# One table of powers for both directions of a state-space mixer, made during the first macaron half

### Which function is being tuned?

```python
x = x + 0.5 * _L0_ffn_ref(_layernorm(x), ...)      # two layers: attention in windows, then a * gelu(g) @ w2
x = x + _L0_attn_ref(_layernorm(x), ...)           # the mixer
x = x + 0.5 * _L0_ffn_ref(_layernorm(x), ...)

# the mixer, for channel h, state n, position l
xz = einsum('bld,ed->bel', hidden_states, in_proj_w);  x, z = split(xz, 2, axis=1)
x = silu(conv4(x) + conv_b)                        # depthwise, causal, 4 taps
dtA = dt * (A_re + 1j * A_im);  dB = (exp(dtA) - 1) / A
vand = exp(dtA[:, :, None] * ell)                  # the powers
K = 2 * real(einsum('hn,hnl->hl', C * dB, vand))
y = causal_conv(x, K) + D_skip * x                 # over 1024 positions, by FFT in the reference
out = einsum('bel,de->bld', y * silu(z), out_proj_w)
```

### What was edited?

There is one table `e_t` of plain powers for both directions. VectorE makes it in the first half, from step 22 on (`spread_powers`, `coefficients`, and 24 operations of `table_op`, so many per step as `PIECE_OPS` says), in the place of buffers that attention no longer uses. The power steps start at step 3. The coefficients go into two small tensors: `cb`, with which the K sum is a matmul, and `kab`, which multiplies the scanned states. The reversed table for the states is `e_t` transposed through a ring of four buffers (`vring`); states are made by channel pairs (32 columns) and written out by pairs (32 by 32 blocks). The first half's steps end at 35; the last feed-forward chunk and the mixer's norms are interleaved by hand. 13 buffers hold Toeplitz matrices in the place of 8, and eleven of them can be loaded before the states are done.

```diff
-TV = list(range(16)) + [16 * a for a in range(8)] + [16 * a + 1 for a in range(8)] + [P]
+TV = list(range(16)) + [16 * a for a in range(8)] + [P]
+PIECES = ((0, 0), (0, 1), (0, 2), (1, 1), (1, 2), (0, 3), (1, 0), (1, 3))
+PIECE_OPS = {27: 2, 28: 2, 30: 2, 31: 2, 32: 4, 33: 3, 34: 3, 35: 6}
-TRING = 8
+TRING = 13
+VRING = 4
+SHARED_STEPS = 36
...
+        def steps(m):
+            return range(LAST_STEP + 1 if m else SHARED_STEPS)
...
 # macaron_act, gelus(c)
-                act.activation(spare[:, 1:2], spare[:, 0:1], ACT.Exp)
+                if m == 0 and c == 3:
+                    act.wait_ge(s_pw, POWER_STEPS)
+                    for i in range(2):
+                        act.activation(wf[:, i, :], wf[:, i, :], ACT.Sin).then_inc(s_trig, 1)
+                    act.activation(grow, grow, ACT.Exp).then_inc(s_mag, 1)
+                else:
+                    act.activation(spare[:, 1:2], spare[:, 0:1], ACT.Exp)
...
 # macaron_dve, the end of each step k
-                elif m == 0 and k >= 8 and power < POWER_STEPS:
-                    power_step(dve, power)
-                    power += 1
+                if m == 0:
+                    for _ in range(0 if k < 3 or ups_at(k) is not None else 2 if k < 9 else 1):
+                        if power < POWER_STEPS:
+                            power_step(dve, power)
+                            power += 1
+                    if k == 22:
+                        spread_powers(dve)
+                    elif k == 23:
+                        coefficients(dve, 0)
+                    elif k == 24:
+                        coefficients(dve, 1)
+                    elif k == 26:
+                        coefficients(dve, 2)
+                    for _ in range(PIECE_OPS.get(k, 0)):
+                        table_op(dve, piece)
+                        piece += 1
...
+        def table_op(dve, i):
+            n, op = divmod(i, 3)
+            c, at = PIECES[n]
+            gs = slice(at * GC, (at + 1) * GC)
+            shape = (P, GC, 8, 16)
...
+            if op == 0:
...
+                dve.tensor_tensor(o4, left(0), right(c), ALU.mult)
+            elif op == 1:
+                if n:
+                    dve.wait_ge(s_e, n)
+                dve.tensor_tensor(t4, left(1), right(1 - c), ALU.mult).then_inc(s_eo1, 1)
+            else:
+                dve.wait_ge(s_eo1, n + 1)
+                dve.tensor_tensor(o4, o4, t4, ALU.add if c else ALU.subtract).then_inc(s_e, 1)
...
 # mixer_pe: norms of chunks 0 to 2 (11 to 13), of the last inner chunk (14), of chunk 3 (15)
-            mix_norm_pe(pe)
+            norm_center(pe, 11, bank[2], main(0))
+            norm_center(pe, 12, bank[3], main(1))
...
+            norm_center(pe, 14, OB, hsh)
+            norm_var(pe, 13, bank[0])
+            norm_spread(pe, 11, bank[2])
+            norm_var(pe, 14, OB)
...
+            project_in(0)
+            norm_spread(pe, 14, OB)
+            project_in(1)
+            for f in HB_ORDER:
+                up_block(pe, DEPTH - 1, f)
+            for s in range(GR // 4):
+                for c in range(2):
+                    for j in range(4):
+                        g = 4 * s + j
+                        last = pe.matmul(bank[s // 4][32 * j:32 * j + GC, s % 4 * P:(s % 4 + 1) * P], cb[:, c, g, :],
+                                         e_t[:, c, g, :], start=(c == 0), stop=(c == 1), skip_group_check=True)
+            last.then_inc(s_kk, 1)
+            down_blocks(pe, DEPTH - 1)
+            project_in(2)
...
-            for g in range(GR):
-                last = pe.matmul(bank[7][:, half * P:(half + 1) * P], sel[:, P - GC - GC * j:2 * P - GC - GC * j],
-                                 g_t[:, 0, g, :], start=(j == 0), stop=(j == P // GC - 1), skip_group_check=True)
...
+            def states(n):
+                for j in range(4):
+                    for u in range(GC // 2):
+                        last = pe.matmul(bank[b][32 * u:32 * (u + 1), at:at + 2 * TILES],
+                                         vring[n % VRING][:, j, 32 * u:32 * (u + 1)],
+                                         x_tok[:, g * GC // 2 + u, 0:4:3, :],
+                                         start=True, stop=True, skip_group_check=True)
+                last.then_inc(s_u, 1)
+            for n in range(VUNITS):
+                if n + 2 < VUNITS:
+                    v_transposes(n + 2)
+                states(n)
+                if n % 2 and 10 + n // 2 < 4 * CHUNKS:
+                    project_in(10 + n // 2)
...
 # out of the states, in mixer_pe
-                pe.wait_ge(s_r, 2 * q + 2)
+                pe.wait_ge(s_r, q // 4 + 1)
                 for j in range(4):
                     for c in range(2):
-                        last = pe.matmul(bank[4 + q % 4][:, j * P:(j + 1) * P],
-                                         rbd[:, q % 2, c, j, :, :].rearrange("p h t -> p (h t)"),
-                                         g_t[:, c, 4 * q + j, :], start=False, stop=(c == 1), skip_group_check=True)
+                        for u in range(GC // 2):
+                            h = slice(32 * u, 32 * (u + 1))
+                            last = pe.matmul(bank[4 + q % 4][h, j * P:(j + 1) * P],
+                                             rbd[h, c, 4 * q + j, :, :].rearrange("p h t -> p (h t)"),
+                                             e_t[h, c, 4 * q + j, :], start=False, stop=(c == 1), skip_group_check=True)
...
 # mixer_dve: the scan, then the coefficients
-            for j in range(1, SEQ_TILES):
+            for j in range(1, SEQ_TILES - 1):
                 tt(pa, u5[:, :, :, :, j - 1], wr, ALU.mult)
-                tt(pb[:, 0], u5[:, 1, :, :, j - 1], wi, ALU.mult)
-                link(tt(pb[:, 1], u5[:, 0, :, :, j - 1], wi, ALU.mult))
-                link(tt(u5[:, :, :, :, j], u5[:, :, :, :, j], pa, ALU.add))
-                tt(u5[:, 0, :, :, j], u5[:, 0, :, :, j], pb[:, 0], ALU.subtract)
-                link(tt(u5[:, 1, :, :, j], u5[:, 1, :, :, j], pb[:, 1], ALU.add))
+                link(dve, tt(pb, u5[:, ::-1, :, :, j - 1], wi, ALU.mult))
+                link(dve, tt(u5[:, :, :, :, j], u5[:, :, :, :, j], pa, ALU.add))
+                link(dve, tt(u5[:, :, :, :, j], u5[:, :, :, :, j], pb, ALU.add))
...
 # mixer_sync, before the load of Toeplitz buffer g
                 if g >= TRING:
                     sp.wait_ge(s_tg, g - TRING + 1)
-                elif g % 2 == 0:
-                    sp.wait_ge(s_u, 2 * g + 4)
+                elif g == 6:
+                    sp.wait_ge(s_e, len(PIECES))
+                elif g == 7:
+                    sp.wait_ge(s_fin, LCHUNKS)
+                elif g == 11:
+                    sp.wait_ge(s_u, VUNITS)
```

More of the change, by code:

```diff
@@ L140, in build @@
-        ysb = xs.rearrange("p a b c -> p (a b c)").rearrange("p (h t) -> p h t", t=TILES)
-        x_tok = take(DIN // 2, 4, TILES)
+        take = carver(E_AT, WT_AT)
+        e_t = take(2, GR, P)
+        vring = [take(4, P) for _ in range(VRING)]
+        toep = [take(GC, P) for _ in range(10)]
+        x_tok = take(DIN // 2, 4, TILES)
+        toep.append(arena[:, WT_AT:WT_AT + GC * P].rearrange("p (a b) -> p a b", a=GC))
+        toep = toep[0:6] + toep[10:11] + toep[6:10]
+        toep += [arena[:, V_AT + i * GC * P:V_AT + (i + 1) * GC * P].rearrange("p (a b) -> p a b", a=GC)
+                 for i in range(2)]
@@ L142, in build @@
+        xs = vk.rearrange("p (a b c) -> p a b c", a=2, b=TILES)
+        ysb = vk.rearrange("p (h t) -> p h t", t=TILES)
         zs = [xb, xa]
-        toep = [v_t[:, i % 2, i // 2 * GC:(i // 2 + 1) * GC, :] for i in range(TRING)]
         take = carver(WT_AT, ARENA)
         w_t = take(2, GR, NTV)
-        ust_at = take(2, GR, TILES)
-        ust = ust_at
+        ust = take(2, GR, TILES)
         sh = take(2, GR, TILES)
-        rbd = take(2, 2, 4, GC, TILES)
+        rbd = take(2, GR, 2, TILES)
@@ L150, in build @@
         tmp = sqf
-        yz = rbd.rearrange("p a b c d e -> p (a b c d e)").rearrange("p (a b) -> p a b", a=4)
+        yz = rbd.rearrange("p a b c d -> p (a b c d)").rearrange("p (a b) -> p a b", a=4)
         ipw = take(2 * DIN)
         opw = take(2, D)
-        sel = take(SEL)
+        cb = take(2, GR, GC)
+        kab = take(2, 2, GR)
+        wl = take(2, GR)
+        wi2 = take(2, GR)
         tv = take(NTV)
         blockd = take(GC)
-        early = rbd.rearrange("p a b c d e -> p (a b c d e)")
+        pair = take(2)
@@ L164, in build @@
[L164 to L170, removed]
+        kp = early.rearrange("p (s t) -> p s t", t=P)
+        take = carver(E_AT, XS_AT)
@@ L171, in build @@
+        grow, ph, kk, _ = take(GR * NTV), take(GR * NTV), take(GR * NTV), take(3 * GR * (32 - NTV))
         hs = take(T)
@@ L367, in norm_scale, with inner_norm @@
             dve.tensor_tensor(dst, dst, bk[:, :], ALU.mult).then_inc(s_yn, 1)
+        def inner_norm(m, c):
```

(219 more changed lines are left out.)

401 lines of the change are left out of this document (139 added, 262 removed).

### Where does the old version spend its time?

One profiled execution on the slowest core, in us unless ns is written; L12 is line 12 of the kernel. 1 busy time (PEld: TensorE's weight loads), 2 busy tenths in 40 slices (PEclk: granted clock), 3 DMA queues, 4 the chain that ended last, 5 costly groups with the idle time before them and its releaser, 6 DMA issues. The chain is left out here.

```text
span 973.5 us, 21343 instructions
## 1 busy us (share of the span) xinstructions
PE 867.4 (89%) x8064; PEld 574.8 (59%) x8064; DVE 649.7 (67%) x1198; ACT 597.5 (61%) x1760; POOL 581.5 (60%) x263
## 2 busy tenths in 40 slices
PE   4899999999999986789687786899999999999975
PEld 2576666756666663455565663666666676666642
DVE  3777787877878762399197135886777676687631
ACT  1478877878787763424310122878787787778742
POOL 4978676758667640279940005987667676766600
PEclk9889999999999998769897797999999999999997
DMA  5132311111101010000059931111112111110101
GB/s 191 47 100 80 120 45 34 45 34 34 45 23 45 23 34 11 1 1 1 11 146 286 262 151 33 45 45 34 45 28 51 33 45 34 33 35 23 45 8 47
DMA packets 55113, 57.32 MB, mean 59 GB/s; under 512 B 4666, under 2 KB 40036, under 8 KB 54756
## 3 DMA queue, kind: packets, MB, share of 16 engines
q1 hardware_dynamic: 55012, 55.96, 21.8%
HBM read 27.37 MB, written 3.41 MB: 32 GB/s over the span
## 5 line engine op out<-in xcount | busy, mean ns | idle before, releaser
L877 POOL TENSOR_TENSOR arena<-arena 128x1024 f32<-128x1024 f32 x64 | 151.1, 2361 | 146.0 <-DVE arena L751 145.4
L884 POOL TENSOR_TENSOR rn<-smax,exp_half 128x16 f32<-128x16 f32 x64 | 187.9, 2935 | 17.6 <-DVE smax L790 14.7
L692 ACT ACTIVATE arena<-bank,mx 128x128 f32<-128x128 f32 x512 | 181.1, 405 | 1.8 <-DVE mx L760 1.8
L657 ACT ACTIVATE arena<-bank 128x512 f32<-128x512 f32 x128 | 77.0, 601 | 128.7 <-DVE arena L751 128.4
L356 POOL TENSOR_TENSOR rstd<-vare,exp_half 128x4 f32<-128x4 f32 x28 | 29.0, 1037 | 188.8 <-DVE vare L350 188.8
L892 POOL TENSOR_TENSOR arena<-arena,rn 128x1024 f32<-128x1024 f32 x64 | 127.4, 1991 | 5.0
L692 ACT ACTIVATION_READ_ACCUMULATOR arena<-bank,mx 128x1 f32 x512 | 125.6, 245 | 0.0
L749 DVE TENSOR_TENSOR arena<-bank,arena 128x512 f32<-128x512 f32 x128 | 87.5, 684 | 17.7 <-PE bank L417 16.7
L760 DVE TENSOR_REDUCE mx<-bank 128x4 f32<-128x512 f32 x128 | 82.3, 685 | 21.8 <-PE bank L473 20.5
L772 DVE TENSOR_TENSOR arena<-arena,rsum 128x512 f32<-128x512 f32 x128 | 94.4, 779 | 2.2
L577 PE MATMUL bank<-arena,w 128*128 128x512 f32 (+1 forms) x192 | 90.1, 620 | 1.6 <-DVE arena L367 1.6
(11 more groups left out here) (165 smaller groups left out, 1780.4 us busy)
## 6 DMA issues: line engine op xcount, KB each, us to landing
vmix<-v SPq DMA_DIRECT2D x128, 128.0 KB, 2.3
arena<-kpad SPq DMA_DIRECT2D x32, 512.0 KB, 7.2
arena<-xa SPq DMA_DIRECT2D x32, 128.0 KB, 2.4
arena<-xb SPq DMA_DIRECT2D x32, 128.0 KB, 2.3
arena<-in_wqkv SPq DMA_DIRECT2D x4, 768.0 KB, 7.9
rotd<-arena SPq DMA_DIRECT2D x1, 2048.0 KB, 8.6
arena<-rotd SPq DMA_DIRECT2D x1, 2048.0 KB, 7.8
x_main<-in_x SPq DMA_DIRECT2D x4, 256.0 KB, 4.4
```

The costliest lines, as they stand in the source:

```text
L657: act.activation(sq[t % 2][:, at:at + INNER], bk[:, :], ACT.Square).then_inc(s_to, 1)
L692: last = act.activation(prob[:, r, j, :], SC[r][:, j * P:(j + 1) * P], ACT.Exp, bias=mx[:, 4 * r + j:4 * r + j + 1], accum_out=esum[:, t % ...
L877: pool.tensor_tensor(t1[t % 2], t1[t % 2], t2[t % 2], ALU.add).then_inc(s_add, 1)
L884: pool.tensor_tensor(rn[:, :], smax[:, t % 2, :], exp_half[:, :], ALU.pow).then_inc(s_rn, 1)
```

### How fast was the old version?

| | before |
|---|---|
| median of 3 runs | 977.92 us |
| the profiled execution's own time | 975.63 us |
| its span | 973.5 us |
| TensorE matmul busy | 867.4 us (89%) |
| VectorE busy | 649.7 us (67%) |
| ScalarE busy | 597.5 us (61%) |
| GpSimd busy | 581.5 us (60%) |
| mean granted TensorE clock | 0.946 |

### Did it help?

The kernel now needs 2.9% less time.

The median went from 978.46 us to 948.07 us (four runs each, 946.86 to 949.36 after): ratio 0.9706, 95% interval 0.9671 to 0.9742. The profiled execution took 948.96 us, its span is 947.2 us. The forecast of 951 us is near, but two of its terms were each off by some 16 us and hid one another.

The account below looks back on a forecast made before the run. TensorE was taken to bound the macaron halves, and waits on tables and transfers the mixer. From 977.9 us, minus 32 in the mixer plus 5 in the first half, about 951 us; 8 in 10 between 935 and 968.

Parts of the forecast that it names:

- the mixer's gain: Mixer, from last attention step to second half: read-out ends near 537 instead of 569.29 us, 32 us gained.
- the first half's cost: First half: 24 table operations, 36 us on VectorE, go partly into its slack; 5 us charged for delays.
- The projections start 14 us after the attention's end: Mixer start: x projections begin beside the last feed-forward chunk, near 396 us, instead of at 424.14 us.
- x ends 66 us after the attention: Mixer: with up blocks, kernel sums and down blocks in between, x ends near 448 instead of 458 us.
- States in 35 us: Mixer: 512 small matmuls with 64 transposes between take about 35 us, ending near 483 instead of 509 us.
- Scan and coefficients 15 us: Mixer, after the states: scan and coefficient product take 15 us, about as before.
- Read-out near 39 us: Mixer's end: Toeplitz matmuls find eleven of 32 buffers filled; read-out ends near 537 instead of 569.29 us.
- The table ready before the mixer: Ahead of the states: the table exists before the mixer, where 8.12 us were spent waiting for GpSimd's table.
- The other way that the forecast named: Whole kernel slower: 42 us of VectorE work on the path, narrow matmuls halving the gain to 16; 1004 us, chance 0.04.

### Why the forecast came out: two terms mis-sized, one against the other

The main cause of the measured outcome is the mixer: it became 48.0 us shorter (197.7 to 149.7 us between the first half's last output projection and the second half), of which the first half gave back 21.8 us (382.9 to 404.7). The second half did not change (392.9 and 392.8). In these two executions that is 26 us; the medians differ by 30.4. Of the 48.0 us, 29.3 lie between the last x transposes and the end of the states (51.2 to 21.9), 12.1 ahead of that, where the x projections now start beside the last feed-forward chunk (75.2 to 63.1), and 6.2 in the read-out (43.9 to 37.7). The granted clock rose with it, from 0.69 to 0.79 ahead of the first x projection and from 0.82 to 0.92 in the read-out; how much of the gain is the clock's was not tried. The forecast had set 32 us for the mixer's gain and 5 us for the first half's cost; both were some 16 us too small, and that their sum still landed within 3 us of the measured time is luck.

- **The first half's cost: forecast 5 us, measured 21.8.** This is the step that failed. The forecast took VectorE's busy share, 31 of 40 us, as room for most of 36 us of table operations; the 24 operations took 30.9 us. But VectorE's operations run in program order, and one fits only where nothing behind it is awaited. With the 24 operations left out, the last output projection of the first half came at 387.15 us in the place of 403.66, and the kernel took 929.75 us. Some 14 us of that are the operations'; 2.1 us were there before the first of them. With the 16 late ones moved, same number and same work, behind the normalisation that TensorE waits for and between the norms, 7.3 us of the first half came back and up to 4.8 us behind it, and the kernel took 938.11 us. The loss is largest in the tail of the software pipeline, where no other tile fills TensorE's wait: 6.53 us for one normalisation in the place of 3.00, with three operations of 1.22 us ahead of it.
- **ScalarE in the first half: not in the forecast.** The sines and the exponential need two table loads between the gelus and the next query copy; step 22, the one behind them, became 5.2 us longer. With the sines left out it was 4.5 us shorter and the kernel took 944.58 us. The remaining 3 us or so of the first half, most of them in steps 23 to 26, where the coefficients are made, were not tried.
- **The projections start 14 us after the attention's end: right.** It was 14.1 us. The table pieces queued ahead of the first norm cost 2 to 5 us of that: from the start of the last output projection it took 15.1 us; with the operations left out it took 10.0 us at a granted clock of 1.00, and with the table made in the mixer instead 13.0 us at 0.74.
- **x ends 66 us after the attention: near, 63.1.** The kernel sums took 3.68 us where 6 were set, and the last chunk's up blocks 5.31 where 7.18 were taken from the trace before.
- **States in 35 us: mis-sized, 21.9.** A unit of 32 small matmul records took 0.46 us and its transposes 0.60. The forecast gave the stage as long as transposes and states took before (35.7 us), because it saw the many narrow matmuls as a cost; they were the gain. Before, a unit was 1.05 us of full matmuls on TensorE and 1.67 us of mask and reduction on VectorE, which states by pairs do without. TensorE waited for VectorE only 2.6 us in all, so both had to fall; 16 units at 0.46 in the place of 1.05 us are some 9 us, an estimate from these rows that no run tried.
- **Scan and coefficients 15 us: right, 15.8. Read-out near 39 us: right, 37.7.** The gain there is the 13 buffers for Toeplitz matrices: with 8 the read-out took 43.8 us, as before, TensorE waited 11.9 us for transfers in the place of 2.4, and the kernel took 956.56 us, of which a second half that was 5.7 us longer in the trace is a part.
- **The table ready before the mixer: less than it seemed.** The path from the end of x to the end of the states fell from 51.2 us to 21.9, the largest single gain. With the same table made in the mixer instead, beside the x projections, TensorE waited 3.8 us for it and 5.35 us went to the kernel sums, and the kernel took 943.46 us, no slower than the change. The gain comes with one table small enough for VectorE alone, transposes that alternate with the states, and states by pairs; that it is made in the first half adds nothing that these runs could measure. By the two timelines, 15.4 of the 29.3 us are the kernel sums and the wait for GpSimd's table, which left this stretch (the sums stand earlier now, with 3.68 us), and 13.9 are transposes and states (35.7 to 21.9). No run tried the three apart.

The other way that the forecast named, that all 42 us of inserted work land on the path while the mixer gains only 16, came half true on its first side: the first half lost 21.8 us. With a mixer gain of 16 us the kernel would have become some 6 us slower; it was 48.

### What carries over to other kernels?

A free share of an in-order engine is not room: before work is put there, look in its timeline for the operation that another engine waits for, and put the work behind it, where the idle time is. The drained end of a software pipeline was the worst place here: of 3.7 us ahead of the awaited operation 3.5 were paid. And a forecast that lands should still be taken apart by stages; this one landed by two errors of some 16 us.

### What did the runs show of the hardware?

Narrow matmuls were cheaper, and narrow blocks less of a help, than expected. The state matmuls (128 by 32 weights, 32 columns) took 0.46 us for 32 records at a granted clock of 1.00. In the read-out, 64 records of 32 by 32 blocks took 1.95 us, exactly as long as the 16 full 128 by 128 records that they replaced in the kernel before: a quarter of each array side used, four times the instructions, no gain. The timelines after and before:

```profile
510.55 1.95 PE L1327 MATMUL bank<-arena 32*32 32x128 f32 x64
```

```profile
560.86 1.95 PE L1174 MATMUL bank<-arena 128*128 128x128 f32 x16
```

The Trainium skill, TensorEngine Tiling (Array Packing), section Instruction Overhead, says that each matmul carries about 60 cycles of overhead. By that figure, at the full 2.4 GHz, 64 records would have 1.6 us of overhead alone and 32 records 0.8 us (estimates from the page, if the overheads add up). The 1.95 us of the trace do not contradict it; the 0.46 us of the state matmuls do, so there the overheads do not add up record by record, and the measurement decides.

A table load of ScalarE took 1.28 us, and the next activation started 0.01 us after it (the load at 242.70 us, the activation at 243.99). The Trainium skill, ScalarE: Activation LUTs, section What ACT_TABLE_LOAD costs, gives 1283 ns for the load, with which the trace agrees, and a drain of about 1380 ns with every switch, of which these rows show nothing: the load itself began 0.02 us after the end of the last gelu (241.99 us, 0.69 long). The measurement decides here.
